# A fused attention and expert kernel: masks added within VectorE's maxima, 28 places for probabilities, early jobs moved to GpSimd, and a new order

## The diff under test

1. The mask of the diagonal is no longer a product. Where a score unit holds the diagonal, VectorE adds a mask (now 128 x 512, zero but for the last 128 columns) and takes the maximum in one `tensor_tensor_reduce`, whose elementwise result goes back into the bank.
2. From block 6 on the ring of probabilities has 28 places instead of 12: besides `prob` it uses `x_t` and `x_in`, which the early stages have done with. From there the value products go four key tiles at a time, not two. `cmat` shrinks from 4 places to 3, and the last stage's buffers move to the first half of `k_z`.
3. `split_low` moves from VectorE to GpSimd, and the zeroing of `k_z`'s second half, in eight pieces, becomes steps of GpSimd's list.
4. The order of all engines' lists is new.

```diff
+DEEP_FROM, DEEP_RING, DEEP_AT_ONCE = 6, 28, 4
+C_RING = 3
+def at_once(b):
+    return DEEP_AT_ONCE if b >= DEEP_FROM else AT_ONCE
 def pair(b, j):
-    return range(j, j + AT_ONCE)
+    return range(j, j + at_once(b))
+DEEP_TILE = sum(key_tiles(b) for b in range(DEEP_FROM))
+def p_place(tile):
+    return tile % (P_RING // GROUP) if tile < DEEP_TILE else (tile - DEEP_TILE) % (DEEP_RING // GROUP)
+def p_last(tile):
+    return max((m for m in range(tile) if p_place(m) == p_place(tile)), default=None)
...
 ORDER = {
...
-        "split_low": ("dve", [("split_low", n) for n in range(PIECES_GU + PIECES_DN)]),
+        "split_low": ("pool", [("split_low", n) for n in range(PIECES_GU + PIECES_DN)]),
+        "zero": ("pool", [("zero", n) for n in range(ZERO_PIECES)]),
...
-        cmat = sb("cmat", [P, QTE_RING, TPB, P], BF16)
+        cmat = sb("cmat", [P, C_RING, TPB, P], BF16)
-        mask_m = sb("mask_m", [P, P], BF16)
+        mask_m = sb("mask_m", [P, BLK], BF16)
...
-        spare = x_in[:, :, :].rearrange("p n c -> p (n c)")
+        spare = k_z[:, 0, :, :].rearrange("p h t -> p (h t)")
...
+        p_places = [flat.rearrange("p (r c) -> p r c", c=BLK) for flat in (
+            prob[:, :, :].rearrange("p r c -> p (r c)"), x_t[:, :, :].rearrange("p k t -> p (k t)"),
+            x_in[:, :, :].rearrange("p n c -> p (n c)")[:, 0:2 * GROUP * BLK])]
+        p_tiles = [flat[:, n:n + GROUP, :] for flat in p_places for n in range(0, flat.shape[1], GROUP)]
...
+                if step[0] == "split_low":
+                    n = step[1]
+                    after(pool, s_split, ("split", n))
+                    nc.gpsimd.tensor_tensor(part(1, n), landing[n], part(0, n).bitcast(F32),
+                                            ALU.subtract).then_inc(s_split_low, 1)
+                if step[0] == "zero":
+                    n = step[1]
+                    if n == 0:
+                        after(pool, s_stats, ("stats", NB - 1))
+                    cols = slice(n * T // ZERO_PIECES, (n + 1) * T // ZERO_PIECES)
+                    nc.gpsimd.memset(k_z[:, 1, :, cols].bitcast(F32), 0.0).then_inc(s_zero, 1)
...
-                    if n >= P_RING:
-                        act.wait_ge(pv_done, (n - P_RING) // GROUP + 1)
-                    nc.scalar.activation(prob[:, n % P_RING, off:], e_bank(step)[:, off:],
+                    if h == 0 and p_last(n // GROUP) is not None:
+                        act.wait_ge(pv_done, p_last(n // GROUP) + 1)
+                    if h == 0 and n // GROUP == DEEP_TILE:
+                        act.wait_ge(s_scatter, 16 * TOP * NT)
+                        after(act, s_proj, ("proj", NB - 1, 2 * KINDS + 1))
+                    nc.scalar.activation(p_tile(b, j)[:, h, off:], e_bank(step)[:, off:],
                                          ACT.Exp, scale=SCALE).then_inc(e_exp, 1)
...
-                    nc.vector.tensor_reduce(mx[:, i % TPB, h, kb:kb + 1], ps_m[:, slot % M_BANKS, 0:width(i, kb)],
-                                            AX.X, ALU.max).then_inc(m_free, 1)
+                    made, largest = ps_m[:, slot % M_BANKS, 0:width(i, kb)], mx[:, i % TPB, h, kb:kb + 1]
+                    if kb == BLOCKS[b][1]:
+                        if slot == m_no[("max", 0, 0, 0, 0)]:
+                            dve.wait_ge(s_const, 48)
+                        nc.vector.tensor_tensor_reduce(made, made, mask_m[:, BLK - width(i, kb):BLK], 1.0, NEG, ALU.add,
+                                                       ALU.max, largest).then_inc(m_free, 1)
+                    else:
+                        nc.vector.tensor_reduce(largest, made, AX.X, ALU.max).then_inc(m_free, 1)
...
-                    mm = pe.matmul(bank, q_st[:, g % HALF, i * P:(i + 1) * P],
-                                   k_z[:, g % HALF, h, kb * BLK:kb * BLK + w], start=True, stop=kb < qb)
-                    if kb == qb:
-                        mm = pe.matmul(bank[:, w - P:w], ident[:, :], mask_m[:, :], start=False, stop=True)
-                    mm.then_inc(m_full, 1)
+                    pe.matmul(bank, q_st[:, g % HALF, i * P:(i + 1) * P],
+                              k_z[:, g % HALF, h, kb * BLK:kb * BLK + w], start=True, stop=True).then_inc(m_full, 1)
...
-                                           prob[:, nth[("exp", b, j, h)] % P_RING, off:],
+                                           p_tile(b, j)[:, h, off:],
```

More of the change, by code:

```diff
@@ L49 @@
 AHEAD = 1
+ZERO_PIECES = 8
 NEG_ROW = D
 KINDS = 3
-ZERO_PIECES = 8
 K_ROT, Q_ROT = 0, 1
@@ L139 @@
     "dve": {"a": "stats", "n": "norm", "x": "store_xt", "v": "vstore", "l": "logit", "b": "gates", "r": "rope",
-        "k": "route", "h": "split_low", "s": "silu", "y": "mix", "z": "resid", "f": "final_dve"},
+        "k": "route", "s": "silu", "y": "mix", "z": "resid", "f": "final_dve"},
     "act": {"a": "root", "b": "sub", "c": "evac", "x": "xround", "t": "tanh_b", "k": "softmax", "h": "split",
@@ L144 @@
     "pool": {"i": "low_e", "c": "causal", "h": "hidden", "l": "low", "t": "scatter", "y": "scatter_y",
-        "m": "mark", "f": "final_pool", "n": "negate"},
[1 row of a table added]
     "sp": {"a": "save", "i": "raw_e", "j": "save_e", "f": "fill", "o": "ones", "q": "load_group",
@@ L150 @@
     "pe":
[L151 to L165, removed]
@@ L166 @@
-        "eedrresvesetsesedessereseveedgeseuseesrsegevesesuesteseseseveesgeuegenuesedeseveesseedrrstvseesodrldrses"
-        "wswsesgugsuestesegugssudseeeeseevdeersesreessveseeseedsesedeeserrveeseseeseseeeveenseeeeesseeveseseeeses"
-        "eeveeseseseesveseeesseeeseevseeeeneeeeveeeeeeeoveeeeeeeloeeeveewwvlowwlww",
-    "dve":
[L170 to L178, removed]
@@ L179 @@
-    "act":
[L180 to L190, removed]
@@ new lines @@
+        "xpppppxpppgguusspsspsspsspgssupssxpsdpgsusgrusdprdpnpsepspegsupsxdesprpssppsspdpprspspsrspsepgeseugsseus"
+        "esegsudsgsrseussegsusdsgrsudsgsrsudgrunesdsrsedsgsusrdsgsuesgsrsussvsdsgdsgsusursesrgseessussdsesrsdsges"
+        "veredsrgseuesudsrsgessusesdesgsdgreuervsuesskdsegserseusedevegkeeruneseseedsrsegesdsrvuedegesersseesessu"
+        "seessvssesesesgsuoeesdsesesersveegeseuesesvsesdsesesesrseesgsesusdseesvsseersdsgsesusesgseesusesersesvse"
+        "esgsesesedserseesvoeeuenesdseesvsesedseseressegesuesesvsesesgssesusesesdesesvsesersesresesgesesusesesvse"
@@ new lines @@
+        "segseesdseesrseesusesvseesdsesesesrseesvssegseesusesedsresesgseesdseuovenesesreegsesevesuesesdesesrseesg"
+        "suesesvsedsesesgsedseseusesvesesresesresesdesesveseoegenesesvsesegsesuesesresusesessesvesesgesesdeserses"
+        "vsseusesesdesrseesdseesrseesvssegesesesetuseesdesdesvseseggseesusesreedrenusvssdessesrstsresesgsdsgseses"
+        "useevednesesrsesrsuseessvsestesesesdseesdesrroeegnusseevstegesusesvsesedsgsesegssusuesrseedsresesesetses"
+        "essesesesdesersesgsegsuesesudsersesvsesetsedsesersedsersesegseseuoegeunestesvseedgeessueedsrresesegesese"
@@ new lines @@
+        "tuseesvsseseseseseesegsuseegseeseusesdesesdeseresrseeoesevesesetseesesedsesersesegsuseesdsersgesevseseus"
+        "eoetsesedesrseesgseesusesevesdesersesegseuesoeevnesestesedsesgesesrsesesuesedseersetsesegsseseusedessevs"
+        "seersesesgseesuessgeesduseevenrsesetsesedsesersesedsesersesegsesesussesgesuesesvstseesgsuesesdesgrseseus"
+        "dersesesetsesevsesedseseresesegseestesedesreseuseseseessegesueoesevseesgessegesesedesseueseserdeueveneoe"
+        "reseteseeseesesesesevesedesressgesesuesdsegeureseoetessevsesedsedsesrressegesesuesesesestegseusesegssude"
@@ new lines @@
+        "ssegeruedesresvesesdesedtesersresesesegeuegneusetseseveessgeeugeeudesereedeersevesessdedsrtsreseseoeesee"
+        "sesegugusstegugusdlrsesedwerseeeeswsesveedeseseesredseeserseeeveeneeseeseeseeeseseseevesseeseseseeseseee"
+        "sseeveeseeeeeeeneoeeeeeeeeeveeeeeeeeleowwvlowwlww",
+    "dve":
+        "aanaxarnrvxlnrsmmsmmmmmmrmmmsrmmvxmsmmsrlmnmrmmsrmmxvmmlrmmrmmmmvrlmmrmmsmmsmmbmmsmmmsmmsmmmsmsmmmmmsmms"
+        "mmmmmsmmsmmmmmsmmmbmmsmmmmmsmmkmmmsmmsmmmmsmkmmsmsmmmkmsmkmmmsmmkmmmmmmmmmmmsmmmmmmsmmmmmkmmmmsmmbmmmmmm"
+        "mmmmmsmmmmsmmmmmmmmmmsmmmmmmmmmsmmmmmmmmsmmmmmmmmsmmmmmmmmmmmmmmsmmmmmmmmmmmmmmmsmmmmmmmmsmmmmmmmmmmmmms"
+        "mmmsmmmmmmmmmmmmmsmmmmmmmsmmmmmmmmmsmmmmmmmmmmmmbmmmmsmmmmmmmmsmmmmmmmmmmmmsmmmmmmmmmsmmmmmmmmsmmmmmmmsm"
+        "mmmmmmmsmmmmmmmmmsmmmmmmmmmmmsmmmmmmmmsmmmmmsmmmmmmmmmmmmsmmmmmmmmmsmsmmmmmmmmmmmmmsmmsmmmmmmmsmmmmmmmsm"
+        "mmmmmmmmmmmmmmsmmsmmmmmmmmmmmmmsmmmmmmmmsmmmmmmmsmmmmmmmsmmmmmmmmmmmmmmsmmmmmmmmsmmmmmmmmmmmssmmmmmmmmmm"
+        "mmmmmmmmmmsmsmmmmmmmmmsmmmmmmmsmmmmmmmmmmmmmmsmmmmmmmsmmmmmmmmmsmmmmmmsmmmmmmmmmsmmmsmmmmmmmmmmmmmsmmmmm"
+        "smmmmssmmmmmmmmmmmsmmsmmssmmmmmmmmmmmmmmssmmsmsmmmmmmmmzmmmmmmmmmmmzmmmmmmmmyymymyyymyymyyyyyyyyyyyyymyz"
+        "zyymyyyyzyyzyyzzf",
@@ new lines @@
+    "act":
+        "bahbhhabccxcchaccbhugugcscchcugccxasugtusgxccsccugecsecxccccsceceeuegueetguesgsudgugsiusgeusgesusegugusg"
```

(65 more changed lines are left out.)

## The computation

```python
xn = _layernorm(x)                                   # x: 1 x 2048 x 256, bf16
# attention: 16 query heads, 4 key/value heads, 16 wide, rotary, causal
q, k, v = xn @ Wq + bq, xn @ Wk + bk, xn @ Wv + bv
attn = jnp.where(causal, rope(q) . rope(k) * scale, finfo.min)
attn_out = (softmax(attn) . v) @ Wo
# experts: 8, the best 2 of each token, plus a shared one, float32
moe_out = sum over top 2 of top_w * ((silu(xn @ w_gate[e]) * (xn @ w_up[e])) @ w_down[e])
shared  = sigmoid(xn @ shared_gate_w) * ((silu(xn @ sw_gate) * (xn @ sw_up)) @ sw_down)
x + attn_out + moe_out + shared
```

## Baseline

| | |
|---|---|
| median of 3 | 565.93 us (565.09 to 567.58) |
| the profiled execution | 566.9 us, span 565.2 us, granted clock 0.987 |
| TensorE (PE) busy | 519.9 us, 92% |
| VectorE (DVE) busy | 482.7 us, 85% |
| ScalarE (ACT) busy | 466.6 us, 83% |
| GpSimd (POOL) busy | 306.5 us, 54% |

### One profiled run, no edit

The page is one execution under the profiler, slowest core; times in us unless marked ns, Lnnn a source line. Parts: engine busy times, 40 slices in busy tenths (PEclk is TensorE's granted clock), DMA queues, the critical chain, the costliest instruction groups (busy, mean ns, idle before and its releaser), DMA issues.

```text
span 565.2 us, 11932 instructions
## 1 busy us (share of the span) xinstructions
PE 519.9 (92%) x3738; PEld 317.2 (56%) x3738; DVE 482.7 (85%) x1012; ACT 466.6 (83%) x1082; POOL 306.5 (54%) x419
## 2 busy tenths in 40 slices
PE   0889999999999999999999999999999999989870
PEld 0447888755465555556665666565555555654340
DVE  8988989988999989998889999888898866655794
ACT  3885654888788889897988889998999999989981
POOL 6023477567868578724355666174355734745343
PEclk9989999999999999999999999999999999999996
DMA  8411406404540452563245552438337345432544
GB/s 258 130 42 35 120 2 212 145 2 155 172 146 20 154 168 73 145 214 104 95 151 196 186 188 82 172 121 195 114 122 239 110 156 178 154 137 82 189 142 130
DMA packets 36287, 76.80 MB, mean 136 GB/s; under 512 B 11392, under 2 KB 25728, under 8 KB 32080
## 3 DMA queue, kind: packets, MB, share of 16 engines
q1 hardware_dynamic: 32992, 67.89, 37.2%
q0 software_dynamic: 3232, 8.15, 4.2%
HBM read 53.45 MB, written 25.07 MB: 139 GB/s over the span
## 4 chain that ended last, share of the span: by engine, by line
PE 66%; DVE 13%; ACT 8%; DMA 6%; issue 5%; SPq 0%; POOL 0%; POOLq 0%; ACTq 0%; DVEq 0%
PE ps_m L1253 18%; PE ps_e L1275 16%; PE ps_gu L1330 11%; PE ps_d L1350 8%; DMA we<-scr_w 6%; PE ps_o L1293 5%; ACT prob L845 5%; DVE mx L1083 3%; DVE y_all L1140 3%; PE ps_m L1256 2%; PE ps_gu L1205 2%; PE ps_m L1302 1%; ACT y_all L812 1%; DVE stats L948 1%; PE ps_gu L1217 1%
## 5 line engine op out<-in xcount | busy, mean ns | idle before, releaser
L1083 DVE TENSOR_REDUCE mx<-ps_m 128x1 f32<-128x512 f32 (+3 forms) x640 | 362.9, 605 | 53.6 <-PE ps_m L1256 26.5
L845 ACT ACTIVATE prob<-ps_e 128x512 bf16<-128x512 f32 (+3 forms) x592 | 298.9, 545 | 38.8 <-PE ps_e L1275 33.9
L1253 PE MATMUL ps_m<-k_z,q_st 128*128 128x512 bf16 (+3 forms) x640 | 220.2, 353 | 1.2 <-DVE mx L1083 1.0
L1275 PE MATMUL ps_e<-qte,k_z 128*128 128x512 bf16 (+3 forms) x592 | 196.7, 352 | 2.5 <-ACT prob L845 0.8
L754 POOL TENSOR_TENSOR work<-u_sb,work 128x256 f32<-128x256 f32 x94 | 68.6, 731 | 91.1 <-DVE work L1128 88.9
L1253 PEld LDWEIGHTS ps_m<-k_z,q_st 128*128 128x128 bf16 x640 | 61.4, 96 | 69.6 <-DVE mx L1083 45.6
L1275 PEld LDWEIGHTS ps_e<-qte,k_z 128*128 128x128 bf16 x592 | 56.2, 97 | 63.4 <-ACT prob L845 43.1
L767 POOL TENSOR_TENSOR h_lo<-work,h_hi 128x256 fp32r<-128x256 f32 x63 | 46.4, 738 | 40.1 <-ACT h_hi L881 39.9
L1330 PE MATMUL ps_gu<-x_r,ws_gu 128*128 128x256 f32 x352 | 67.2, 315 | 0.1
L1330 PE MATMUL ps_gu<-x_c,we 128*128 128x256 f32 x276 | 55.9, 317 | 4.1 <-DMA we<-scr_w 3.9
L744 POOL TENSOR_SCALAR_AFFINE_SELECT prob<-prob 128x512 bf16<-128x512 bf16 x64 | 41.1, 645 | 34.1 <-ACT prob L845 33.1
(11 more groups left out here) (139 smaller groups left out, 616.5 us busy)
## 6 DMA issues: line engine op xcount, KB each, us to landing
we<-scr_w SPq DMA_DIRECT2D x23, 1280.0 KB, 5.9
scr_w<-we SPq DMA_DIRECT2D x8, 1280.0 KB, 8.0
land<-in_wex SPq DMA_DIRECT2D x8, 640.0 KB, 5.0
scr_s<-in_blank SPq DMA_DIRECT2D x1, 2967.0 KB, 16.1
land<-scr_s SPq DMA_DIRECT2D x23, 128.0 KB, 3.4
ws_gu<-scr_y SPq DMA_DIRECT2D x10, 256.0 KB, 4.7
x_in<-in_x SPq DMA_DIRECT2D x8, 256.0 KB, 3.9
out<-y_all SPq DMA_DIRECT2D x8, 256.0 KB, 2.2
```

Source lines behind the costliest of these rows:

```text
L845: nc.scalar.activation(prob[:, n % P_RING, off:], e_bank(step)[:, off:], ACT.Exp, scale=SCALE).then_inc(e_exp, 1)
L1083: nc.vector.tensor_reduce(mx[:, i % TPB, h, kb:kb + 1], ps_m[:, slot % M_BANKS, 0:width(i, kb)], AX.X, ALU.max).then_inc(m_free, 1)
L1253: mm = pe.matmul(bank, q_st[:, g % HALF, i * P:(i + 1) * P], k_z[:, g % HALF, h, kb * BLK:kb * BLK + w], start=True, stop=kb < qb)
L1275: mm = pe.matmul(e_bank(step)[:, off:], k_z[:, BLOCKS[b][0] % HALF, h, j * P:(j + 1) * P], qte[:, b % QTE_RING, off:], start=True, stop=True)
```

## Measured

Change in run time: +0.67%.

The changed kernel took 569.81 us (median of 7, 568.56 to 573.5) where the kernel before took 565.53 us beside it (563.67 to 567.58). The ratio is 1.0067, with a 95% interval of 1.0036 to 1.0098: slower by some 4 us, where 557 us was forecast.

What follows compares the result with a forecast made beforehand. Three engines at once (TensorE, VectorE, ScalarE) were taken to hold the kernel's middle; 7 us of TensorE's relief, 4 of the start and 2 of the ring, less 4 for longer maxima, made 9 us: 557 us, range 546 to 570.

Steps and rivals of the forecast that it cites:

- about 4 us of the start come off: In VectorE's busy start, six subtractions leave VectorE, four of them 3.6 us; counted as 4 us less.
- half of TensorE's relief lies on the path: Mid-kernel, 256 mask products leaving TensorE free 14 us; half counts, 7 us, as TensorE alternates with two other engines.
- VectorE's longer maxima: VectorE's 256 maxima that also read a mask and write sums back give back some 8 us, 4 on the path.
- The masked maximum's price: On 256 of VectorE's 640 maxima, adding the mask costs nothing to 60 ns each, 0 to 15 us.
- The opposite case: Combined add and maximum costs 150 ns over a reduction: 38 us more on VectorE, ending at 577 us; slower given 0.18.
- The ring: Twenty-eight places let ScalarE run further ahead of the value products and join four tiles; 2 us less.

## Review

### Why the prediction was wrong

**The main cause of the outcome.** The forecast added up 9 us of gain from three parts, and alone, on the lists of before, none of them gave what the sum counted; one cost time. The microseconds measured are worked out from the ratios:

| part | in the sum, us | measured, us | ratio (95% interval) |
|---|---|---|---|
| masks moved into VectorE's maxima | 7 less, 4 more | 0.2 less | 0.9996 (0.9967 to 1.0025) |
| early jobs moved to GpSimd | 4 less | 2.9 more | 1.0052 (1.0017 to 1.0087) |
| 28 places for probabilities | 2 less | 0.3 more | 1.0006 (0.9978 to 1.0034) |
| all of them, on the old lists | 9 less | 2.2 more | 1.0039 (1.0018 to 1.0060) |
| the changed kernel: also new lists, four key tiles at a time | 9 less | 3.8 more | 1.0067 (1.0036 to 1.0098) |

The masks' gain didn't arrive, and the early jobs on GpSimd are the one part that costs time by itself. By these values over half of the slowdown is there without the new order, but the intervals of the last two rows overlap: what the order and the four tiles at a time add, 0.3%, is smaller than the times resolve.

**Two steps failed.** The larger one gives the sum of the parts its sign on the old lists: "about 4 us of the start come off", where the early jobs alone on GpSimd cost 2.9 us, 7 us from the forecast. The other is "half of TensorE's relief lies on the path", 7 us, less 4 us for VectorE's longer maxima: the masks' move alone left 0.2 us of these 3. The half was a guess from the fact that TensorE alternates with VectorE and ScalarE. The 14 us that TensorE gave up (an estimate) came back as 24 us more of weight loads waiting, 62.0 us instead of 45.6 for VectorE's banks and 50.7 instead of 43.1 for ScalarE's exponentials. The profile already spoke against the half, as I read it: between 100 and 500 us TensorE's weight loads stood 42 us for VectorE and 38 us for ScalarE, and an engine that waits for others can be expected to gain little by less work of its own. VectorE waited for TensorE too, 47.2 us over the span (26.5 for mask products, 20.7 for scores), and with the masks moved still 40.2 us.

**The masked maximum's price** was right: 0 to 60 ns were forecast for each, and the starts show some 15 ns. The opposite case, 150 ns or 577 us, would fit the sum of the mean durations (437 + 141 against 420 ns), yet the accumulator's read overlaps the next operation. How 38 us more on VectorE would make 577 us, the forecast doesn't say. It was not the mechanism of the slowdown.

**The start, a gain of 4 us in the forecast.** The subtractions did leave VectorE, but GpSimd took 1.67 to 2.18 us for one where VectorE took 0.88 to 0.95, and VectorE's bf16 operations stood beside them: four scalings took 2.42 us instead of 0.88, an addition of 64 x 512 took 1.82 instead of 0.42. TensorE's waits for `x_t`, the transposed input behind those scalings, grew from 2.1 to 5.9 us, while its first wait, for the scalings themselves, fell from 13.1 to 11.1. The forecast had priced only the work that left an engine, and nothing for what the engine that took it over does to its neighbour. The Trainium skill, in "SBUF — State Buffer", section "Who interferes with whom", says that a VectorE operation with two inputs in SBUF contends with a GpSimd operation that reads SBUF, that one in a two-port mode contends with GpSimd, and that of the latter two whoever issues first holds the shared ports for its whole instruction while the other stands; the trace agrees, the first of the four scalings taking 1.83 us and ending 0.08 us after GpSimd's 1.81 us operation.

**The ring** was forecast at 2 us and gave nothing that the times resolve, 1.0006 (0.9978 to 1.0034). Why wasn't looked into.

**The new order** the prediction didn't price at all. With the early jobs put back on VectorE in the changed kernel it took 1.0169 (1.0139 to 1.0198), worse than with them on GpSimd. So the lists and the parts don't add up: the same move costs 0.5% on the old lists and is worth 1% on the new ones, at least against the one place in VectorE's new list that was tried. On the new lists the start on GpSimd is therefore not shown to be the cause.

The traces put 4 us of the changed kernel's lag between 100 and 126 us, where a routing step, a chain of small operations, holds VectorE for 3.9 us (2.4 us before), TensorE waits 2.3 us and then runs partly at the lower clock (mean 0.74 for 5 us). Here too VectorE stood beside GpSimd: four operations of at most 8 columns took 0.58 to 0.71 us and ended with one of GpSimd's, where in the kernel before only one did. With all the parts on the old lists the step took 2.4 us and this lag is absent, so it is the order that put GpSimd's jobs there (four tiles at a time begin only with block 6, later than this). I estimate that the wait of 2.3 us and the 3.4 us at half the clock behind it, which cost up to 1.7, make the 4 us. Exchanging that step with the join behind it (queries with their negated maxima, which TensorE waits for) left the step at 3.9 us and the loss where it was (1.0105, 1.0060 to 1.0150). Neither GpSimd's list nor TensorE's was changed there to see whether it recovers. Nor is it a net loss of 4 us: the kernel with all the parts on the old lists ended 3.5 us behind as well, losing 2 of them after 237 us, where the changed kernel lost less than 1. These lags rest on single traces, and how four tiles at a time act without the new lists stays open.

**A rival that no run separates** is TensorE's clock. Its mean granted share was 0.980 in the changed kernel and 0.986 in the kernel before (medians), which is, as an estimate, 3 us of work at the full clock (0.006 of 569 us), about the whole slowdown. The drop at 124 us followed a wait, so the clock may be how the waits cost time and not a cause beside them. It doesn't order the parts: the ring alone, with 0.9845, was no slower, and all the parts on the old lists, with 0.984, were 0.4% slower.

### What to carry to other kernels

An engine whose weight loads wait for two others gains little from less work of its own: look at who it waits for, and expect the freed time to turn into waits. Before giving a job to an idle GpSimd, look at what VectorE does in that moment; here bf16 scalings, bf16 additions and float32 copies of 8 columns stood until GpSimd's operation ended. When every engine works down a fixed list, a part and the order belong together: measure a part on the old lists and on the new, since it can cost on one and seem to pay on the other. Check a new order also for which jobs of GpSimd it puts beside VectorE's.

### What the runs showed of the hardware

- `tensor_tensor_reduce` on VectorE runs as a custom operation and a read of the accumulator of 141 ns, but in a stream it costs only some 15 ns more than a plain reduction of the same width, from start to start (0.215 against 0.198 us at 128 columns, 0.339 against 0.330 at 256).
- A GpSimd subtraction of 128 x 704 float32 took 1.67 to 2.18 us, 0.88 on VectorE. Four bf16 scalings of VectorE beside a GpSimd subtraction took 2.42 us instead of 0.88, and a float32 copy of 8 columns 0.64 us instead of 0.17; each ran until GpSimd's operation ended (the first scaling 0.08 us after it, the copy 0.03).
- TensorE's granted clock fell to half (1.2 GHz) for 3.4 us at a time inside the span: once in the kernel before and five times in the changed one, apart from the last 11.3 and 8.3 us of their spans, which ran at 1.2 GHz too. The one from 124.2 to 127.6 us came behind TensorE's wait of 2.3 us.
